# VectorE's work of the attention stage runs one group ahead, between the additions of the group before

### What is the reference?

```python
proj = (x @ Wp.T).reshape(-1, H, FO)
scores_src = jnp.sum(proj * a_src, axis=-1)
scores_trg = jnp.sum(proj * a_trg, axis=-1)
s = jax.nn.leaky_relu(scores_src[src] + scores_trg[trg], negative_slope=0.2)
s = s - jnp.max(s)
exp_s = jnp.exp(s)
denom = jax.ops.segment_sum(exp_s, trg, num_segments=N)
attn = exp_s / (denom[trg] + 1e-16)
out = jax.ops.segment_sum(proj[src] * attn[:, :, None], trg, num_segments=N)
```

### What was edited?

For group n + 1 VectorE's scores, scalings and one sort step are put between the additions of group n, at fixed places; group 0 gets its scores and scalings ahead of the loop. The target's score is one reduction over three terms instead of a copy and two additions, and semaphores stand in place of the drains of the score chain. The other engines' programs are unchanged.

```diff
-def in_rings(eng, body):
-    for n in range(NG):
-        body(n, n % 6, n // 3)
...
@@ -1142,6 +1130,7 @@
         s_p, s_dist = sem("at_s_p"), sem("at_s_dist")
         s_near, s_hot, s_hot_t, s_fetch, s_diff, s_exp, s_msg, s_agg, s_acc = (sem("at_" + x) for x in (
             "s_near", "s_hot", "s_hot_t", "s_fetch", "s_diff", "s_exp", "s_msg", "s_agg", "s_acc"))
+        s_own, s_raw, s_leaky = sem("at_s_own"), sem("at_s_raw"), sem("at_s_leaky")
         parts = [(q, list(range(4 * q, min(4 * q + 4, G)))) for q in range((G + 3) // 4)]
         NQ = len(parts)
         keys = [sb(f"at_keys{u}", [128, FS], F32) for u in range(2)]
@@ -1251,51 +1240,80 @@
                 sorter = local_sort()
                 due = lambda n: min(max(n - 2, 0), steps + 1)
 
-                def step(n, w, lap):
-                    u, v = w % 2, w % 3
-                    f = p_f[u][:, 0:4 * H * G].rearrange("p (g s) -> p g s", g=G)
+                def fetched(n):
+                    return p_f[n % 2][:, 0:4 * H * G].rearrange("p (g s) -> p g s", g=G)
+
+                def target_scores(n):
                     dve.wait_ge(s_fetch, n + 1)
-                    dve.tensor_copy(own[:, :, :], f[:, :, 3 * H:4 * H])
-                    dve.drain()
-                    for k in (2, 1):
-                        dve.tensor_tensor(own[:, :, :], own[:, :, :], f[:, :, H * k:H * k + H], ALU.add)
-                        dve.drain()
-                    dve.wait_ge(s_gath[v], lap * (16 * G) + 16 * G)
-                    dve.tensor_tensor(zs[:, :, :], rows[v][:, :, C:TW], own[:, :, :], ALU.add)
-                    dve.drain()
+                    dve.tensor_reduce(own[:, :, :], fetched(n)[:, :, H:4 * H].rearrange("p g (k h) -> p g h k", k=3),
+                                      AX.X, ALU.add).then_inc(s_own, 1)
+
+                def edge_scores(n):
+                    dve.wait_ge(s_own, n + 1)
+                    dve.wait_ge(s_gath[n % 3], 16 * G * (n // 3 + 1))
+                    dve.tensor_tensor(zs[:, :, :], rows[n % 3][:, :, C:TW], own[:, :, :], ALU.add).then_inc(s_raw, 1)
+
+                def leaky_scores(n):
+                    dve.wait_ge(s_raw, n + 1)
                     dve.scalar_tensor_tensor(out=zs[:, :, :], in0=zs[:, :, :], scalar=0.2, in1=zs[:, :, :],
-                                             op0=ALU.mult, op1=ALU.max)
-                    dve.drain()
-                    dve.tensor_tensor(diff[:, :, :], zs[:, :, :], f[:, :, 0:H], ALU.subtract).then_inc(s_diff, 1)
-                    flat = zs[:, :, :].rearrange("p g h -> p (g h)")
-                    dve.tensor_tensor(smax[:, :], smax[:, :], flat, ALU.max)
-                    dve.wait_ge(s_exp, n + 1)
-                    def scale_rows(q):
-                        gs = parts[q][1]
-                        part = rows[v][:, gs[0]:gs[-1] + 1, :]
-                        dve.tensor_tensor(part[:, :, 0:C].rearrange("p g (h f) -> p g h f", h=H),
-                                          part[:, :, 0:C].rearrange("p g (h f) -> p g h f", h=H),
-                                          part[:, :, C:TW].unsqueeze(3).broadcast_to((128, len(gs), H, D)),
-                                          ALU.mult).then_inc(s_msg, 1)
-
-                    scale_rows(0)
-                    scale_rows(1)
-                    tiles = tiles_of(nc, mybir.EngineType.DVE, m.tile_dst, n)
+                                             op0=ALU.mult, op1=ALU.max).then_inc(s_leaky, 1)
+
+                def below_bound(n):
+                    dve.wait_ge(s_leaky, n + 1)
+                    dve.tensor_tensor(diff[:, :, :], zs[:, :, :], fetched(n)[:, :, 0:H], ALU.subtract).then_inc(s_diff, 1)
+
+                def keep_top(n):
+                    dve.tensor_tensor(smax[:, :], smax[:, :], zs[:, :, :].rearrange("p g h -> p (g h)"), ALU.max)
+
+                def scale_rows(n, q):
+                    if q == 0:
+                        dve.wait_ge(s_exp, n + 1)
+                    gs = parts[q][1]
+                    part = rows[n % 3][:, gs[0]:gs[-1] + 1, :]
+                    dve.tensor_tensor(part[:, :, 0:C].rearrange("p g (h f) -> p g h f", h=H),
+                                      part[:, :, 0:C].rearrange("p g (h f) -> p g h f", h=H),
+                                      part[:, :, C:TW].unsqueeze(3).broadcast_to((128, len(gs), H, D)),
+                                      ALU.mult).then_inc(s_msg, 1)
+
+                def add_tile(n, g, tile):
+                    if n * G + g > 0:
+                        dve.wait_ge(s_acc, n * G + g)
+                    dve.wait_ge(s_agg, n * G + g + 1)
+                    row = acc[:, bass.ds(tile, 1), :].rearrange("p o w -> p (o w)")
+                    dve.tensor_tensor(row, row, p_a[(n * G + g) % BANKS][0:P, 0:TW], ALU.add).then_inc(s_acc, 1)
+
+                target_scores(0)
+                edge_scores(0)
+                leaky_scores(0)
+                below_bound(0)
+                keep_top(0)
+                for q in range(NQ):
+                    scale_rows(0, q)
+                ahead = tiles_of(nc, mybir.EngineType.DVE, m.tile_dst, 0)
+                for n in range(NG):
+                    tiles, more = ahead, n + 1 < NG
                     for g in range(G):
-                        if not (isinstance(n, int) and n == 0 and g == 0):
-                            dve.wait_ge(s_acc, n * G + g)
-                        dve.wait_ge(s_agg, n * G + g + 1)
-                        row = acc[:, bass.ds(tiles[g], 1), :].rearrange("p o w -> p (o w)")
-                        dve.tensor_tensor(row, row, p_a[(n * G + g) % BANKS][0:P, 0:TW], ALU.add).then_inc(s_acc, 1)
-                        if g in (1, 3):
-                            scale_rows(2 + g // 2)
+                        add_tile(n, g, tiles[g])
+                        if g == 0 and more:
+                            target_scores(n + 1)
+                        if g == 1 and more:
+                            edge_scores(n + 1)
+                        if g == 2 and more:
+                            leaky_scores(n + 1)
+                        if g == 3 and more:
+                            below_bound(n + 1)
+                        if g == 4 and more:
+                            keep_top(n + 1)
+                        if g == 5:
+                            for k in range(due(n), due(n + 1)):
+                                next(sorter, None)
+                        if g in (6, 8, 9, 10) and more:
+                            scale_rows(n + 1, max(g - 7, 0))
+                        if g == 9 and more:
+                            ahead = tiles_of(nc, mybir.EngineType.DVE, m.tile_dst, n + 1)
                         for q, gs in parts:
                             if g == gs[-1] and n + 2 < NG:
                                 one_hot(n + 2, n % 2, gs)
-                    for k in range(due(n), due(n + 1)):
-                        next(sorter, None)
-
-                in_rings(dve, step)
 
             @block.tensor
             def _(pe):
```

More of the change, by code:

```diff
@@ L1045, in _ @@
                 all_of(pe, self.parts["tensor"])
-def in_rings(eng, body):
-    for n in range(NG):
-        body(n, n % 6, n // 3)
-def rounds(n, u, each):
-    return (n // 2 + 1) * each if isinstance(n, int) else (n - u) * (each // 2) + each
 def tiles_of(nc, engine, tile_of, n):
```

### What did one profiled run look like?

The page is one execution under the profiler, slowest core; times in us unless marked ns, Lnnn a source line. Parts: engine busy times, 40 slices in busy tenths (PEclk is TensorE's granted clock), DMA queues, the critical chain, the costliest instruction groups (busy, mean ns, idle before and its releaser), DMA issues. The chain is left out here.

```text
span 7312.8 us, 87370 instructions
## 1 busy us (share of the span) xinstructions
PE 5302.0 (73%) x25217; PEld 3676.0 (50%) x25217; DVE 5146.4 (70%) x11724; ACT 1896.9 (26%) x4599; POOL 3425.1 (47%) x3444
## 2 busy tenths in 40 slices
PE   5887774555545555543989979898899899984992
PEld 2456652333333443331664434444678787773661
DVE  6767777888888877767657677777776676764333
ACT  0334442222222322212414400010222222222220
POOL 0000006777777777750000076666677676755005
PEclk8999996777777777766989989999999999985996
DMA  2100004455455555554713332233333333352223
GB/s 87 41 30 1 1 4 121 124 123 126 123 125 127 134 132 130 130 103 115 201 39 132 133 98 82 84 86 90 89 98 97 95 97 93 100 122 95 64 63 121
DMA packets 368589, 704.52 MB, mean 96 GB/s; under 512 B 62713, under 2 KB 231946, under 8 KB 361099
## 3 DMA queue, kind: packets, MB, share of 16 engines
q0 software_dynamic: 164352, 455.61, 24.5%
q1 hardware_dynamic: 203765, 243.32, 10.0%
HBM read 546.83 MB, written 151.87 MB: 96 GB/s over the span
## 5 line engine op out<-in xcount | busy, mean ns | idle before, releaser
L2091 POOL DMA_INDIRECT ag_rows<-table,row_src x1612 | 1591.0, 987 | 1658.3 <-POOLq L2975 934.4
L1160 POOL DMA_INDIRECT at_rows<-table,row_dst x1612 | 1634.1, 1014 | 491.0 <-issue 448.0
L1326 PE MATMUL at_p_a<-at_rows,at_hot 128*125 128x264 f32 x3224 | 1133.6, 510 | 1000.9 <-issue 980.7
L1326 PEld LDWEIGHTS at_p_a<-at_rows,at_hot 128*125 128x125 f32 x3224 | 706.0, 245 | 1188.4 <-issue 1049.0
L1289 DVE TENSOR_TENSOR acc<-acc,at_p_a 125x264 f32 x1612 | 686.9, 426 | 244.3 <-PE at_p_a L1326 100.9
L2201 DVE TENSOR_TENSOR mo_prod<-mo_far,mo_twice 125x256 f32<-125x256 f32 x1600 | 579.6, 418 | 51.3 <-issue 44.7
L2461 PE MATMUL mo_p_e<-ag_rows,ag_hot 128*125 128x256 f32 x1612 | 464.1, 412 | 148.9 <-DVE acc L2300 82.7
L1112 POOL PARTITION_ALL_REDUCE sb_top<-sb_top x1 | 0.4, 397 | 1104.2 <-DVE sb_top L1083 1104.2
L1276 DVE TENSOR_TENSOR at_rows<-at_rows 128x1024 f32<-128x1024 f32 x496 | 496.5, 1021 | 22.0 <-ACT at_rows L1208 21.7
L2300 DVE TENSOR_TENSOR acc<-acc,mo_p_e 125x256 f32 x806 | 336.5, 418 | 249.2 <-PE mo_p_e L2461 99.2
L2461 PE MATMUL mo_p_m<-ag_rows,ag_hot 128*125 128x256 f32 x1612 | 461.9, 411 | 41.9 <-DVE acc L2300 40.9
(11 more groups left out here) (516 smaller groups left out, 9672.6 us busy)
## 6 DMA issues: line engine op xcount, KB each, us to landing
at_wide<-node_t SPq DMA_DIRECT2D x124, 406.2 KB
moe_in<-ones SPq DMA_DIRECT2D x8, 6272.0 KB, 47.2
table<-rt_row SPq DMA_DIRECT2D x50, 1000.0 KB
at_rows<-table,row_dst POOLq DMA_INDIRECT x1612
ag_rows<-table,row_src POOLq DMA_INDIRECT x1612
acc<-moe_in SPq DMA_DIRECT2D x105, 128.0 KB, 2.1
moe_out<-acc SPq DMA_DIRECT2D x105, 128.0 KB, 1.7
table<-row SPq DMA_DIRECT2D x50, 128.9 KB
```

The source lines that it names most:

```text
L1160: pool.indirect_dma_start(out=rows[n % 3][:, g, :], out_offset=None, in_=m.table0, in_offset=bass.IndirectOffsetOnAxis(ap=row_i[:, n * G + ...
L1326: pe.matmul(p_a[k % BANKS][0:P, 0:TW], hot[n % 2][:, g, :], rows[n % 3][:, g, :], start=True, stop=True).then_inc(s_agg, 1)
L2091: pool.indirect_dma_start(out=rows[:, i % RING, j, :], out_offset=None, in_=m.table1, in_offset=bass.IndirectOffsetOnAxis(ap=row_i[:, 2 * ...
```

### How long did it take before?

| what | value |
|---|---|
| time, median of 3 runs | 7319.91 us (7317.76 to 7327.11) |
| span of the profiled execution | 7312.8 us |
| first to last addition L1289 | 1147.5 to 3270.5 us |
| busy share of the whole span: TensorE matmul, VectorE, ScalarE, GpSimd | 73%, 70%, 26%, 47% |
| gathers L1160 | 1612, mean 1014 ns |
| a gather that starts while VectorE adds, at 2715.57 us | 0.95 us, with 0.30 us before it |
| additions L1289 | 1612, mean 426 ns |
| scalings L1276, parts of four tiles and of one | mean 1021 ns over all |
| one-hots L1220 | mean 582 ns |
| sort exchanges L1120 and L1121, one each in a step | mean 1212 ns each |

### Did it help?

Slower: a run takes 0.56% more time than it did.

The changed kernel takes 7356.28 us (median of 4 runs, 7352.6 to 7377.03) against 7320.03 us before: a ratio of 1.0056, 95% interval 1.0043 to 1.0068. It is slower by about 36 us. The profiled spans are 7352.8 and 7312.8 us, 40.0 us apart.

The account below looks back on a forecast made before the run. The prediction took GpSimd, issuing the gathers, to bound the stage. Stretch terms of -34 us and +20 us and about 4 us for a longer end summed to -10 us; set a little lower, the forecast was 7303 us, range 7235 to 7365 us.

Parts of the forecast that it names:

- two main terms: Gather stretch over the groups: -34 us in 68 groups with a sort step, +20 us in 56 without.
- That GpSimd bounds the stage: In this stage GpSimd, issuing the gathers, sets the pace, never waiting longer than its own issue gap of 0.304 us.
- That VectorE falls below GpSimd by the change: In the 68 groups with a sort step, VectorE's time drops under GpSimd's, which then sets the pace.
- about 2 us a group that it was to lose: VectorE's group gets about 2 us shorter: an addition and a copy, drains, and 0.82 us idle for the first product.
- That scalings stretch gathers: A gather starting during a VectorE scaling ends late, taking 1.10 or 1.94 us instead of 0.95 us.
- The undisturbed 0.95 us: A gather not disturbed takes 0.95 us beside its 0.30 us gap, so 13 need 16.25 us.
- The estimates of the stretch: After the change, gathers are stretched by 0.9 us a group with a sort step and 0.75 us without.
- The starting values, 1.4 and 0.4 us: Stretch of the gathers in the kernel before: 1.4 us a group with a sort step, 0.4 us without.
- That separation is what makes the stretch grow: The scalings now stand apart, and each can catch a gather's start; without a sort step stretch goes from 0.4 to 0.75 us.
- The longer end: At the end the last gathered group goes through the previous group's rest and then 13 additions, about 4 us longer.
- The step from the sum to the forecast: From the sum of -10 us the likeliest case was put a little lower, since pairs may catch less than counted.
- The strongest way to the other side: Three separate scalings each catch a gather in every group: 1.5 us of stretch, 186 against about 119 us, ending at 7391 us.

### Why was the prediction wrong?

The forecast was 7303 us with 7235 to 7365 us as its range, and faster by over 0.2% was given as the likeliest outcome (0.45, against 0.27 for slower). The time, 7356.28 us, is inside the range, near its upper end, but the kernel became slower by 0.56%. That the range held it is no merit of the sum, whose two main terms were both far off.

The main cause: GpSimd issues the gathers one after another without a pause, and a gather that starts while VectorE works on operands that both lie in SBUF ends only 0.82 us after that instruction, up to 1.0 us late. The change left GpSimd as the pacemaker in all groups. In groups without a sort step it moved VectorE's scalings to places where they hold gathers longer: the stretch, which is what the 13 gathers of a group take beyond 13 x 0.945 us, went from 0.53 to 1.19 us a group. With a sort step it stayed nearly the same, 1.25 and 1.19 us. With the scalings reading one operand from PSUM, so that they hold nothing, the changed kernel took 7283.96 us, 0.9963 of the kernel before where the unaltered change has 1.0056.

Point by point (period means the time from one group's gathers to the next's):

- **That GpSimd bounds the stage** was right for the groups without a sort step and wrong for those with one. It was read from GpSimd's idle time, 0.30 us before each gather and never more. But with the scalings' operand in PSUM in the kernel before, the gathers got shorter and the period of groups with a sort step stayed nearly as it was (17.48 to 17.39 us), and waits of up to 2.7 us appeared on GpSimd. VectorE set the pace there; the held gather took just the time that GpSimd had over. That VectorE falls below GpSimd by the change was right: it now waits for a gather in all 124 groups, before in 41. Of the about 2 us a group that it was to lose, 1.0 us shows as busy time (128 us over 124 groups); the rest would be idle time, and no run separates that.
- **That scalings stretch gathers** was right: with the operand in PSUM in the changed kernel the stretch without a sort step fell from 1.19 to 0.14 us. The undisturbed 0.95 us is right as well (median 946 ns), though the gather read for it, at 2715.57 us, starts as the pair of scalings ends (2713.22 + 2.36 = 2715.58) and not during an addition.
- **The estimates of the stretch, 0.9 us with a sort step and 0.75 us without, are the step that failed.** Both are 1.19 us. The starting values, 1.4 and 0.4 us, were off too: over all gathers they are 1.25 and 0.53. With a sort step -34 us were forecast, and the 65 groups gained 0.06 us each (17.48 to 17.41), about -4 us. Without one +20 us were forecast and 56 x (17.41 - 16.76), or +36 us, came. With a sort step the scalings did hold less than before, 0.60 instead of 1.12 us a group, but the sort's exchanges, moved between the additions, held 0.53 instead of 0.10. Without one a middling catch had been taken, as if a scaling met the gathers at a random moment. It does not: VectorE's scores start when a gather lands, gathers start every 1.25 us, and so the scalings keep nearly the same place against them. The first scaling starts 3.38 us after the scores (the middle of the 56 groups), right where a gather starts. When it is ahead of the gather (by 0.09 us in the group at 2714 us) it holds it for 1.0 us; when it is behind, the second scaling, 2.4 us later, mostly does. One of the two held a gather for over 0.9 us in 46 of 56 groups. Moving one 0.26 us instruction ahead of the first scaling alone brought the period without a sort step from 17.41 to 16.92 us and the kernel to 7334.89 us.
- **That separation is what makes the stretch grow** was how the prediction put it (the scalings "now stand apart"). This fell. With the first two scalings together again, at the place of the first, the kernel took 7383.68 us, slower still, and the two held as much as they did apart. What counts is where each scaling begins against the gathers.
- **The one-hots were missing from the count,** but they decided nothing here: in the changed kernel they hold 0.02 us a group. Only with the scalings harmless did they show: gathers that started in a one-hot took 1.31 us, and groups with a sort step kept 1.01 us of stretch, 0.43 us of it from one-hots and 0.54 from exchanges.
- **The longer end, about +4 us,** was right: 5.2 us.
- **The step from the sum to the forecast:** the terms gave -10 us and the forecast lies 7 us lower, on the ground that the scalings may catch less than counted. Without a sort step they caught more.
- **The strongest way to the other side,** three separate scalings that each catch a gather a half to a full microsecond, 1.5 us of stretch in every group and 7391 us, named the mechanism that decided (its 119 us for the kernel before are 118 by its own terms, 68 x 1.4 + 56 x 0.4). Its size was 1.19 us, and mostly one scaling catches a gather nearly whole and the third a little (0.18 us), not all three.

The Trainium skill, in "SBUF — State Buffer", section "Who interferes with whom", says that a VectorE instruction with two SBUF inputs contends with a GpSimd instruction that reads SBUF, and that one with at most one SBUF input, outside the two-port modes, does not contend. The gather takes its row numbers from an SBUF tile. By that rule the trace agrees: 1.95 us for a gather that starts in a scaling from SBUF alone, 0.95 us with one operand in PSUM.

What stays open is whether the change with its scalings on good places would beat the kernel before in both halves; no such placement was tried. The runs give a hint of what is to be had: with scalings that hold nothing the change took 7283.96 us (ratio 0.9963) and the kernel before 7296.47 us (0.9977). The intervals of the two overlap, so a gain from the interleaving alone is not shown. It is no bound either, since in both the exchanges and one-hots still hold gathers.

### What carries over to other kernels?

An engine that shows the same idle gap in front of each instruction may still not be the bottleneck: where its instructions get longer under another engine's hold, slack hides in their busy time, so look for their commonest duration (0.95 us here) and for who runs when one takes 1.95. When VectorE's work is moved beside a stream of GpSimd gathers, count the instructions with all operands in SBUF, and place them against the gathers' starts from the trace instead of taking an average, and look at more than one group, as here the one first looked at was of the rarer kind. Where an operand could come from PSUM, as in two of the runs here, the scalings held nothing.

### What did the runs show of the hardware?

- A gather is held only by an instruction that runs when it starts. Over the kernel before and the three changed ones with scalings from SBUF alone, none of the 276 gathers that started up to 0.10 us ahead of a scaling was held by it; all 140 that started 0.05 to 0.12 us behind one were, and 23 of the 52 that started 0.01 to 0.04 us behind one. In single groups: a scaling that starts 0.05 us behind a gather's start leaves it at 0.94 us and itself takes the usual 1.22 us; one that starts 0.09 us ahead of it makes it 1.95 us. The held gather ends 0.82 us after the scaling (2714.02 + 1.22 = 2715.24, 2714.11 + 1.95 = 2716.06), and one that starts in the last 0.01 us of a pair is not held: 0.95 us, at 2715.57 us in the kernel before. The Trainium skill's section named above says that whoever issues first gets the shared ports for the whole instruction and the other blocks (it says so of the two-port modes). Here a gather that starts second is held, though its end comes 0.82 us and not a full 0.95 us after the scaling's; a running gather does not hold a scaling back, and the measurement decides.
- One-hots (0.67 us) and sort exchanges (1.22 us), both with SBUF operands alone, hold gathers as the scalings do: 1.31 and 1.47 us instead of 0.95 in the groups looked at.
- Two streams that are coupled in this way can lock together. In the kernel before, with a sort step, the first scaling of the pair held a gather for over 0.9 us in 48 of 65 groups, mostly starting 0.10 us ahead of it, while GpSimd's idle time stayed at 0.30 us a gather. That hid that VectorE was the slower one.
